# Small-head attention: the value products of a unit in two runs in place of three, with six probability buffers

## The diff under test

The value products of chunks 0 and 1 stood at place 4.6 of their unit, those of 2 and 3 at 8.6, those of 4, 5 and 6 at 13.1. Now chunks 0 to 3 all stand at 8.6. There are six probability buffers in place of four, 1024 float32 elements per partition each. Both small-head stages use this function.

```diff
-    SB, MB, PB = 2, 3, 4
+    SB, MB, PB = 2, 3, 6
...
             for k in range(NCH):
                 timed += [(base + 2 * k - 2, dict(kind="S", chunk=k, queries=q2, **f)),
-                          (base + (2 * (k | 1) + 2.6 if k < NCH - 3 else last + 1.5 * (k == NCH - 1 and u == G * QT - 1)), dict(kind="PV", chunk=k, **f))]
+                          (base + (8.6 if k < NCH - 3 else last + 1.5 * (k == NCH - 1 and u == G * QT - 1)), dict(kind="PV", chunk=k, **f))]
```

## What the kernel has to compute

```python
def _L0_xattn_ref(q, k, v, ...):     # q [256,128], k and v from context [1601,64]; 16 heads of 8
    scores = einsum("qhd,khd->hqk", q @ Wq + bq, k @ Wk + bk) * 8 ** -0.5
    attn = softmax(scores, axis=-1)
    return einsum("hqk,khd->qhd", attn, v @ Wv + bv) @ Wo + bo

x = x + _L0_xattn_ref(_layernorm(x), ctx_512, ctx_512, ...)
x = x + _L0_ffn_ref(_layernorm(x), ...)
...                                  # layers 1 and 2
x = x + _L3_xattn_ref(_layernorm(x), ctx_512, ...)
x = x + _L3_ffn_ref(_layernorm(x), ...)
```

## The kernel as it stood

| | |
|---|---|
| median of 3 runs | 569.26 us (567.05 to 579.04) |
| profiled execution | 569.12 us, span 567.3 us on its slowest core |
| PE busy | 465.9 us (82%) |
| DVE busy | 329.6 us (58%) |
| ACT busy | 306.8 us (54%) |
| POOL busy | 312.8 us (55%) |
| exponentials L636 | x112, 105.2 us |
| maxima L749 | x192, 122.7 us |
| scores L465 | x208, 63.5 us |
| maxima products L508 | x256, 70.7 us |
| value products L485 | x1664, 55.3 us |

### One profiled run, no edit

How to read it: one execution, slowest core, us unless ns; L and a number is a source line. 1 busy time by engine, 2 the same in 40 slices (tenths; PEclk the granted TensorE clock), 3 DMA queues, 4 the chain that set the end, 5 groups by cost and what they waited for, 6 DMA issues and landing times. The chain is left out here.

```text
span 567.3 us, 10366 instructions; the slowest of 8 cores (562.5 to 567.3 us)
## 1 busy us (share of the span) xinstructions
PE 465.9 (82%) x3918; PEld 260.3 (46%) x3918; DVE 329.6 (58%) x728; ACT 306.8 (54%) x489; POOL 312.8 (55%) x241
## 2 busy tenths in 40 slices
PE   6899899767778999999999522575978997999586
PEld 4455445536323555555555312133654553555353
DVE  4588788066657555665550166323646985881374
ACT  5578788614313445554534214243557785986453
POOL 4899986035002887777878500040447999870034
PEclk7799999955569999999999755575889998999598
DMA  7200221050010000000000000001010002220000
GB/s 157 66 3 2 73 79 30 1 117 1 0 39 0 1 2 0 1 2 0 1 2 2 0 12 0 1 2 41 1 44 18 2 2 61 82 68 17 1 1 9
DMA packets 10107, 13.33 MB, mean 23 GB/s; under 512 B 3382, under 2 KB 5569, under 8 KB 9931
## 3 DMA queue, kind: packets, MB, share of 16 engines
q1 hardware_dynamic: 9899, 12.27, 8.3%
q10 hardware_dynamic: 160, 0.41, 0.4%
HBM read 12.54 MB, written 0.13 MB: 22 GB/s over the span
## 5 line engine op out<-in xcount | busy, mean ns | idle before, releaser
L749 DVE TENSOR_REDUCE a_mx<-a_ps_m 128x1 f32<-128x512 f32 x192 | 122.7, 685 | 36.5 <-PE a_ps_m L508 35.7
L636 ACT ACTIVATE a_prob<-a_ps_s 128x1024 f32<-128x1024 f32 (+1 forms) x112 | 105.2, 959 | 23.4 <-PE a_ps_s L465 20.4
L1386 DVE TENSOR_REDUCE a_mx<-a_ps_m 128x1 f32<-128x400 f32 (+1 forms) x128 | 68.9, 570 | 41.1 <-PE a_ps_m L1266 39.7
L1329 ACT ACTIVATE a_prob<-a_ps_s 128x1024 f32<-128x1024 f32 (+1 forms) x56 | 53.5, 961 | 52.2 <-PE a_ps_s L1243 52.0
L1436 POOL TENSOR_TENSOR a_sum_w<-a_sum_w,a_prob 128x1024 f32<-128x1024 f32 x32 | 75.2, 2352 | 8.7 <-ACT a_prob L1329 5.0
L508 PE MATMUL a_ps_m<-a_k,a_q 128*128 128x512 f16 (+1 forms) x256 | 70.7, 340 | 0.3 <-DVE a_mx L749 0.3
L465 PE MATMUL a_ps_s<-a_q,a_k 128*128 128x512 f16 (+1 forms) x208 | 63.5, 383 | 5.9 <-ACT a_prob L636 4.7
L485 PE MATMUL a_ps_o<-a_prob,a_v 128*9 128x128 f32 (+1 forms) x1664 | 55.3, 276 | 0.0
L485 PEld LDWEIGHTS a_ps_o<-a_prob,a_v 128*9 128x9 f32 (+1 forms) x1664 | 41.0, 91 | 17.5 <-issue 16.8
L1255 PE MATMUL a_ps_o<-a_prob,ctx_v 128*64 128x256 f32 (+1 forms) x416 | 48.7, 383 | 0.0
L1432 POOL TENSOR_TENSOR a_sum_w<-a_prob 128x1024 f32<-128x1024 f32 x8 | 18.8, 2345 | 47.2 <-ACT a_prob L1329 47.2
(11 more groups left out here) (381 smaller groups left out, 819.8 us busy)
## 6 DMA issues: line engine op xcount, KB each, us to landing
a_raw_w<-in_f_wg SPq DMA_DIRECT2D x7, 256.0 KB, 5.1
a_raw_w<-in_f_wu SPq DMA_DIRECT2D x7, 256.0 KB, 3.0
a_raw_w<-in_f_wd SPq DMA_DIRECT2D x7, 256.0 KB, 2.9
weights<-in_f_we SPq DMA_DIRECT2D x1, 512.0 KB
weights<-in_a_wq SPq DMA_DIRECT2D x1, 512.0 KB, 5.9
weights<-in_a_wo SPq DMA_DIRECT2D x1, 512.0 KB, 8.7
weights<-in_f_w SPq DMA_DIRECT2D x2, 256.0 KB, 2.7
ctx_v<-in_ctxV SPq DMA_DIRECT2D x1, 416.0 KB, 5.4
```

The source lines that it names most:

```text
L636: nc.scalar.activation(prob[0:n, m % PB, 0:width], op["slot"][0:n, 0:width], ACT.Exp).then_inc(ex, 1)
L749: nc.vector.reduce_max(mx[:, op["par"], op["j"], op["piece"]:op["piece"] + 1], bank[:, 0:n], AX.X).then_inc(mr, 1)
L1329: nc.scalar.activation(prob[0:n, m % PB, 0:width], ps_s[m % SB][0:n, 0:width], ACT.Exp).then_inc(ex, 1)
L1386: nc.vector.reduce_max(mx[:, op["q"], op["j"], op["piece"]:op["piece"] + 1], ps_m[(op["count"]["mm"] - 1) % MB][:, 0:n], AX.X).then_inc(mr, 1)
```

## On the chip

The kernel needs nearly the same time, 0.46% more.

The changed kernel took 572.11 us (median of 7 runs, 571.42 to 604.57), the kernel before 569.48 us beside it (7 runs, 567.05 to 600.96). The ratio is 1.0046, with a 95% interval of 1.0026 to 1.0065: 2.6 us slower, where 1.6 us faster was forecast. (Three far slower runs, 579.04 and 600.96 us of the kernel before and 604.57 us of the changed one, are left out of the ratio; in the last, four cores had a mean granted clock of 0.77 where the others had 0.87.)

What follows compares the result with a forecast made beforehand. TensorE was taken to set the pace in the small-head stages, closely followed by VectorE and ScalarE. Removed borders give 3.2 us, the burst takes half: 569.3 - 1.6 = 567.7 us, range 563.5 to 572.0.

Steps and rivals of the forecast that it cites:

- what a run's border costs: Value-product runs, small-head stages: 0.09 us lost going in, 0.11 coming out; 0.20 per unit, 3.2 over 2 stages of 8 units.
- at half of the gain: Small-head stages: often a slot isn't full and TensorE later meets full slots; loss put at half the gain, 1.6 us.
- The burst of the merged run: Merged run of 1.87 us, against two score slots holding ScalarE 2 x 0.94 us and three maxima banks VectorE 3 x 0.64.
- A stretch of 8.70 us: Small-head stages, taken as one unit's length: TensorE busy 8.63 us, VectorE 7.94, ScalarE 7.36.
- The rival that was named: Merged run starves ScalarE or VectorE 0.4 us in each of 16 units: 6.4 against 3.2 saved, 572.5 us; no own chance.

## Review

### Why the prediction was wrong

The forecast was 567.7 us, 1.6 us less than before; measured were 572.11 us, 2.6 us more and just above its range of 563.5 to 572.0.

**The main cause.** A merged run of 32 value products starves VectorE, which then sets the pace of the unit. The run takes 1.76 us, where the run of 16 at the same place took 0.88, and with the query row and one maxima product behind it VectorE gets nothing new for 2.50 us. Of the three maxima banks one goes to that query row, so VectorE has only 1.29 us of work ahead; it is idle 1.21 us behind the run, where it was 0.46 us. Between the runs TensorE has about 3.6 us of work but needs 4.56, since each maxima product waits for a bank that VectorE frees after 0.6 us. Most units went from 9.44 to 9.58 us up to 9.99 to 10.13. Intervention shows it: with VectorE's reductions cut to half their columns the changed kernel takes 567.97 us and the kernel before with the same cut 569.46, so that nothing is left of the cost: four of six units are 0.09 us shorter than without the merged run, one is 0.28 longer. With ScalarE's exponentials cut to three quarters the unit stays at 9.99 us. Six buffers without the merged run take 569.76 us against 569.04, a ratio of 1.0005 with an interval of 0.9987 to 1.0022.

**Right: what a run's border costs.** The removed border was put at 0.20 us a unit. Two separate runs hold TensorE for 0.99 + 0.88 us and the merged one for 1.76, 0.11 less, and one gap of 0.09 going in is gone too. But with VectorE's reductions halved only 0.09 us was kept in four of six units, and in another 0.28 us was lost, with TensorE waiting 0.48 us for ScalarE; the six together are as long as without the merged run (55.11 and 55.14 us). So of the 3.2 us that 16 borders were to give, the units kept nothing even where VectorE had room; that the medians differ by 1.5 us there, close to the half that was forecast, is no support for the forecast's halving.

**The step that failed: "at half of the gain".** The burst of the merged run was weighed against three banks full of reductions (3 x 0.64 us against 1.87 us of run), and its cost then set at 1.6 us, half of the saving, without a sum. Measured, VectorE has 1.29 us ahead and not 1.92, since the query row takes a bank, and must bridge 2.50 us, since the query row and a maxima product stand behind the run; and where the forecast had the change gain 1.6 us net, it costs 6.3 us once the waits told of next are away. VectorE's idle time behind the runs, 0.46 + 0.88 us a unit, should have been read first: a run longer by 0.88 us added 0.75 us to it, and VectorE works 7.9 us in each unit, so 7.9 + 2.1 = 10.0 us. A stretch of 8.70 us was also called a unit's length; the starts of like runs give 9.44 to 9.58, and with that VectorE's margin would have been seen to be only idle time that the runs themselves make. The rival that was named (ScalarE or VectorE starved by 0.4 us in each of 16 units against 0.2 saved, 572.5 us) has the mechanism that came, with VectorE as the engine, but not its size: it makes a unit 0.2 us longer, and most grew by 0.4 to 0.55. That its total lies 0.4 us from the measured one is luck: the wait told of next covers more than half of the cost.

**Why only 2.6 us.** Two stages lose 3 to 4.5 us each by themselves, but the kernel before had a wait in each stage that the slower pace covers: ScalarE stood 1.9 to 2.4 us (first stage) and 3.7 to 4.2 us (second) for a load of experts' weights, whose buffer GpSimd frees late. After the change it stands 0 to 0.4 and 2.2 to 2.6 us. Behind its longer wait the kernel before also lost TensorE's clock in the second stage on seven of eight cores (granted 0.72 to 0.91 from 476 to 482 us); these needed 81.8 to 82.3 us for it, and the eighth, with a wait of 3.7 us and the clock kept, 80.2. With a fourth raw buffer, which takes this wait away in both kernels and leaves one of 0.6 to 0.9 us for the next load in the second stage of the kernel before, the kernel before takes 563.12 us and the changed one 569.43: the price of the change is 6.3 us there. That is 4.5 us in the first stage (77.8 to 82.3) and 3.1 us in the second (77.5 to 80.6), by the mean stage lengths of one profiled run each; their sum, 7.6 us, is more than the 6.3 of the medians, and that difference stays open. A fourth maxima bank, or the query row ahead of the merged run, would test the cause directly. Neither was tried; as for the bank, four banks of scores, three of maxima and one of sums are 8. The Trainium skill, "PSUM — Partial Sum Buffer", Specifications, gives 8 banks per partition; no run here shows that limit.

**A second loss, on half the cores.** In the first unit of the first stage VectorE has one more operation, an addition. On cores 2, 5, 6 and 7 TensorE waited 1.82 to 1.84 us there and the merged run behind it was slow; on the others it waited 0.97 us and the run took its 1.93 us. PE on core 5:

```profile
36.73 0.30 PE L508 MATMUL a_ps_m<-a_k,a_q 128*128 128x65 f16 x4 [1.82 <-DVE a_mx L749]
...
37.72 3.57 PE L485 MATMUL a_ps_o<-a_prob,a_v 128*9 128x128 f32 x64
```

Its stretch, and a merged run later in the same stage, with the granted clock third from the end (PEclk):

```profile
core 5: us, PE busy (x) PEld busy (x) DVE busy (x) ACT busy (x) POOL busy (x), PEclk, DMA share, GB/s
37.72:41.09 3.37, 3.37 (x65) 2.45 (x65) 1.26 (x4) 0.79 (x1) 3.20 (x4) 0.50 0.03 7
59.35:61.11 1.76, 1.76 (x66) 1.73 (x66) 1.26 (x4) 1.33 (x2) 1.68 (x2) 1.00 0.33 81
```

The granted clock was 0.50, 1.2 GHz, for a run of the same work that takes 1.76 us at 2.4 GHz. Those four cores needed 83.8 us for the stage and the others 81.5, so 2.3 us more; the time of the kernel is that of its slowest core. But the wait doesn't decide alone. In two variants of the changed kernel, one with a fourth raw buffer for the experts' weights and one whose exponentials take three quarters of their columns, nine cores waited 1.80 to 1.83 us at this place, four lost the clock behind it, and five kept it. One of the five, core 0 with four raw buffers:

```profile
36.26 0.29 PE L508 MATMUL a_ps_m<-a_k,a_q 128*128 128x65 f16 x4 [1.82 <-DVE a_mx L749]
...
37.26 1.93 PE L485 MATMUL a_ps_o<-a_prob,a_v 128*9 128x128 f32 x64
```

With four raw buffers the stage took 81.4 us on cores that waited 0.96 to 0.98 us, 82.2 on those that waited 1.8 and kept the clock, and 83.7 on those that lost it. So about 0.8 of the 2.3 us is the wait and 1.5 the clock. What decides between cores with the same wait stays open. In the second stage it is the other way round: the kernel before lost the clock behind its long wait on most cores (0.72 to 0.91 from 476 to 482 us on seven of eight), the changed one on none. The Trainium skill, "TensorE: Matmul & The Clock Gate", The HAM clock gate, has the clock at 1.2 or 2.4 GHz by how busy the engine has been lately; the traces agree on the two levels, 0.50 and 1.00; here the lower one came behind waits of 1.82 us and more, though not behind each of them.

### What to carry to other kernels

When several engines feed on one engine's output, read the idle time of each behind that engine's longest run, not its busy share: a longer run adds to it almost one for one (0.75 us for 0.88 here) once it outlasts what the consumer has ahead. Count that work in the trace, since a bank may be lent to something else, as here to the query row. Before trusting a small total, look for a fixed wait, such as a load tied to another engine's progress, that swallows or gives back what a stage gains; here it, with the clock lost behind it, hid 3.7 of 6.3 us, and removing it (563.12 us) was worth more than the change under study.

### What the runs showed of the hardware that had not been expected

The same addition on VectorE (L766, 128x256 float32) took 0.42, 0.89 or 1.74 us, by where a GpSimd subtraction stood. In the changed kernel, core 5, timelines of DVE and POOL:

```profile
34.32 1.74 DVE L766 TENSOR_TENSOR x_sb<-x_sb,weights 128x256 f32<-128x256 f32 x1
```
```profile
34.19 1.60 POOL L843 TENSOR_TENSOR a_k<-a_kf,a_kneg 128x801 f16<-128x801 f32 x1
```

It ended at 36.06, 0.27 us after GpSimd's at 35.79. On core 4 it started at 34.90, GpSimd's ended at 35.50, and it ended at 35.79, 0.29 us behind, having taken 0.89. In the kernel before, on core 7, it started at 37.18 in a gap of GpSimd (37.04 to 37.21) and took 0.42; there GpSimd's next operation (L839) took 2.54 us, and 2.28 on core 5 of the changed kernel. The Trainium skill, "SBUF — State Buffer", SBUF: two separate sides, says that a VectorE operation with two SBUF inputs and a GpSimd one that reads SBUF share a port pair, which one of them holds for a whole instruction; the trace agrees with that in both directions. The 0.85 us between 1.74 and 0.89 is what made TensorE's wait 1.82 us in place of 0.97. In the kernel before the addition took 1.73 to 1.75 us on five cores too, and TensorE waited 1.05 to 1.06 us there and kept its clock.
